# Attention on 32 passes: values of two units weighed in one burst, context laid out transposed

## What was changed

The context arrives transposed: the host hands over a 192 x 8192 array, three loads a pass bring it to `cin` with its channels on the partitions, and ScalarE and VectorE split it from there into the high and low parts of `xt`. The four turns of it a pass on TensorE are gone, and the evictions of the turned x narrow from 512 to 256 columns. Values are weighed for two units (the eight heads of a group, one batch) in one burst at the end of slots 1, 3, 5 and 7, and fill the whole 512 columns of `bank_v`; ScalarE and VectorE take them out in one instruction each. VectorE takes `q00` out one slot sooner, and its second normalisation moves ahead within its slot. The load of the next x and context waits on the split of the context and not on `q00`.

```diff
@@ -111,8 +111,8 @@
         [("o0", PREV)],
         [("k11", CUR), ("q11", CUR), ("f0", EARLIER), ("o1", PREV)],
         [("v10", CUR), ("v11", CUR), ("t0", NEXT), ("t1", NEXT)],
-        [],
-        [("q00", NEXT), ("k00", NEXT), ("q01", NEXT), ("v00", NEXT)],
+        [("q00", NEXT)],
+        [("k00", NEXT), ("q01", NEXT), ("v00", NEXT)],
         [("y0", PREV), ("y1", PREV)],
     ]
     A_EVENTS = [e for slot in A_SLOTS for e in slot]
@@ -124,7 +124,10 @@
     LATE = [("u6", PREV), ("u7", PREV)] + [(f"u{n}", CUR) for n in range(6)]
 
     NEAR = [("u7", PREV)] + [(f"u{n}", CUR) for n in range(7)]
-    LAST = [("u5", PREV), ("u6", PREV), ("u7", PREV)] + [(f"u{n}", CUR) for n in range(5)]
+
+
+    VALUES = {1: ("w3", PREV), 3: ("w0", CUR), 5: ("w1", CUR), 7: ("w2", CUR)}
+    LAST = {0: ("w2", PREV), 2: ("w3", PREV), 4: ("w0", CUR), 6: ("w1", CUR)}
 
     ex = ExitStack()
     with ex:
@@ -228,10 +232,12 @@
             sent = sem("sent")
             a_full, a_done = signal("a_full", A_EVENTS), signal("a_done", A_EVENTS)
             a_hi = signal("a_hi", HI_EVENTS)
+            c_hi, c_lo = signal("c_hi", [("c", NEXT)]), signal("c_lo", [("c", NEXT)])
             s_full, s_low, s_exp = signal("s_full", UNITS), signal("s_low", UNITS), signal("s_exp", UNITS)
             s_inv, s_norm = signal("s_inv", NEAR), signal("s_norm", UNITS)
             t_full, t_copy = signal("t_full", LATE), signal("t_copy", LATE)
-            v_full, v_hi, v_lo = signal("v_full", LATE), signal("v_hi", LATE), signal("v_lo", LAST)
+            v_full, v_hi = (signal(name, list(VALUES.values())) for name in ("v_full", "v_hi"))
+            v_lo = signal("v_lo", list(LAST.values()))
             dve_step = signal("dve_step", [("g_neg", EARLIER)] + [(s, PREV) for s in ("bn2_0", "bn2_1", "agg2", "ln2")])
             route_step = signal("route_step", [(s, EARLIER) for s in (
                 "g_best", "g_sum", "g_where", "g_inv", "g_one", "g_mask", "g_sel", "g_w", "p_pos", "p_one", "p_slot", "slot")])
@@ -296,9 +302,10 @@
                     row = (it + 1) * (2 * P)
                     src = x[bass.ds(row, 2 * P), :].rearrange("(b p) d -> p b d", p=P)
                     sp.dma_start(xin[:, :, :], src).then_inc(x_in, 16)
-                    cs = ctx[bass.ds(row, 2 * P), :].rearrange("(b p) d -> p b d", p=P)
-                    sp.dma_start(cin[:, :, 0:C], cs).then_inc(c_in, 16)
-                    sp.dma_start(cin[:, :, C:2 * P], cs[:, :, P:C]).then_inc(c_in, 16)
+                    cols = bass.ds(row, 2 * P)
+                    sp.dma_start(cin[:, 0, :], ctx[0:P, cols]).then_inc(c_in, 16)
+                    for half in range(2):
+                        sp.dma_start(cin[half * HEAD:(half + 1) * HEAD, 1, :], ctx[P:C, cols]).then_inc(c_in, 16)
 
                 load_x(-1)
                 for n, (sources, hi, _) in enumerate(WEIGHTS):
@@ -315,8 +322,8 @@
                 def body(it):
                     if has(it, NEXT) and not (isinstance(it, int) and it < 0):
 
+                        wait(sp, c_lo, it - 1, "c")
                         wait(sp, ln1_step, it - 1, "ln1")
-                        wait(sp, a_full, it - 1, "q00")
                         load_x(it)
                     if has(it, PREV):
 
@@ -471,8 +478,8 @@
                     src = a_bank(it, name)
                     kind, k = name[0], int(name[-1])
                     if kind == "t":
-                        last = act.activation(xt[0][:, :, k * P:(k + 1) * P],
-                                              src[:, :].rearrange("p (c t) -> p c t", c=DC + 2), ACT.Copy)
+                        last = act.activation(xt[0][:, 0:DC, k * P:(k + 1) * P],
+                                              src[:, 0:D].rearrange("p (c t) -> p c t", c=DC), ACT.Copy)
                     elif kind == "q":
                         last = act.activation(qt[0][:, int(name[1]), 2 * k:2 * k + 2, :],
                                               src[:, :].rearrange("p (c t) -> p c t", c=2), ACT.Copy, scale=-SCALE)
@@ -484,11 +491,11 @@
                                 src[part, :].rearrange("p (c b t) -> p b c t", c=2, b=2), ACT.Copy)
                     last.then_inc(a_hi.sem, 1)
 
-                def hi_out(it, name, n):
+                def hi_out(it, name):
                     wait(act, v_full, it, name)
-                    c = 4 * (n // 4) + 2 * (n % 2)
-                    act.activation(ot[0][:, (n % 4) // 2, c:c + 2, :],
-                                   bank_v[:, 0:2 * P].rearrange("p (c q) -> p c q", c=2), ACT.Copy).then_inc(v_hi.sem, 1)
+                    g, b = int(name[1]) // 2, int(name[1]) % 2
+                    act.activation(ot[0][:, b, 4 * g:4 * g + 4, :],
+                                   bank_v[:, :].rearrange("p (c q) -> p c q", c=4), ACT.Copy).then_inc(v_hi.sem, 1)
 
                 def body(it):
                     for n in range(8):
@@ -507,13 +514,17 @@
                         for name, o in A_SLOTS[n]:
                             if (name, o) in HI_EVENTS and has(it, o):
                                 hi_part(it, name)
+                        if n == 4 and has(it, NEXT):
+
+                            act.wait_ge(c_in, (it + 2) * 48)
+                            act.activation(xt[0][:, DC:, :], cin[:, :, :], ACT.Copy).then_inc(c_hi.sem, 1)
                         if n == 0 and has(it, EARLIER):
 
                             wait(act, dve_step, it - 1, "ln2")
                             act.wait_ge(sent, (it - 2) * 64 + 16)
                             act.activation(rows[:, :, 0:D], xn2[:, :, :], ACT.Copy).then_inc(copied.sem, 1)
-                        if has(it, of):
-                            hi_out(it, late, (n - 2) % 8)
+                        if n in VALUES and has(it, VALUES[n][1]):
+                            hi_out(it, VALUES[n][0])
 
                 iterations(act, body)
 
@@ -554,9 +565,9 @@
                     else:
                         wait(dve, a_full, it, name)
                     if kind == "t":
-                        last = dve.tensor_tensor(xt[1][:, :, k * P:(k + 1) * P],
-                                                 src[:, :].rearrange("p (c t) -> p c t", c=DC + 2),
-                                                 xt[0][:, :, k * P:(k + 1) * P].bitcast(F32), ALU.subtract)
+                        last = dve.tensor_tensor(xt[1][:, 0:DC, k * P:(k + 1) * P],
+                                                 src[:, 0:D].rearrange("p (c t) -> p c t", c=DC),
+                                                 xt[0][:, 0:DC, k * P:(k + 1) * P].bitcast(F32), ALU.subtract)
                     elif kind == "q":
                         g = int(name[1])
                         last = dve.scalar_tensor_tensor(qt[1][:, g, 2 * k:2 * k + 2, :],
@@ -590,13 +601,11 @@
                         last = dve.tensor_tensor(run[:, :], src[:, 2 * E:3 * E], run[:, :], ALU.add)
                     last.then_inc(a_done.sem, 1)
 
-                def low_out(it, name, n):
-                    wait(dve, v_hi, it - 1 if n == 5 else it, name)
-                    c = 4 * (n // 4) + 2 * (n % 2)
-                    dve.tensor_tensor(ot[1][:, (n % 4) // 2, c:c + 2, :],
-                                      bank_v[:, 0:2 * P].rearrange("p (c q) -> p c q", c=2),
-                                      ot[0][:, (n % 4) // 2, c:c + 2, :].bitcast(F32),
-                                      ALU.subtract).then_inc(v_lo.sem, 1)
+                def low_out(it, name):
+                    wait(dve, v_hi, it - 1 if name == "w2" else it, name)
+                    g, b = int(name[1]) // 2, int(name[1]) % 2
+                    dve.tensor_tensor(ot[1][:, b, 4 * g:4 * g + 4, :], bank_v[:, :].rearrange("p (c q) -> p c q", c=4),
+                                      ot[0][:, b, 4 * g:4 * g + 4, :].bitcast(F32), ALU.subtract).then_inc(v_lo.sem, 1)
 
                 def statistics(k, src):
                     for b in range(2):
@@ -678,15 +687,20 @@
                             aggregate(0)
                         if n == 4 and has(it, PREV):
                             aggregate(1)
-                        name, of = LAST[n]
-                        if has(it, of):
-                            low_out(it, name, (n - 3) % 8)
+                        if n == 5 and has(it, PREV):
+                            normalise(it, 1, x1, [xn2[:, b, :] for b in range(2)])
                         made_in = it - 1 if n == 0 else it
-                        for name, of in OUT_SLOTS[n]:
+                        for k, (name, of) in enumerate(OUT_SLOTS[n]):
                             if has(made_in, of):
                                 second_part(made_in, name)
+                            if k == 0 and n in LAST and has(it, LAST[n][1]):
+                                low_out(it, LAST[n][0])
                             if name == "f0" and has(it, EARLIER):
                                 slots_of(it)
```

(48 more changed lines are left out.)

## The program it belongs to

```python
# x: (64, 128, 256), ctx: (64, 128, 192); 16 heads of 64, 8 experts, the best 2 of them taken
x = x + cross_attention(layernorm(x), ctx)   # q = x @ w_q, k = ctx @ w_k, v = ctx @ w_v
                                             # softmax(q k^T * SCALE) v @ w_o + b_o, per batch of 128 tokens
x = x + experts(layernorm(x))                # gate = softmax(x @ gate), best two, weights made to sum to 1
                                             # relu(x @ W1[e] + b1[e]) @ W2[e] + b2[e], summed with the weights
```

## Baseline

| | before |
| --- | --- |
| median of 3 runs | 1788.96 us (1788.36 to 1790.9) |
| the profiled execution's own time | 1789.36 us |
| its span in the profile | 1787.2 us |
| TensorE matmul busy (PE) | 1683.6 us, 94% |
| VectorE busy (DVE) | 1278.0 us, 72% |
| ScalarE busy (ACT) | 1235.5 us, 69% |
| GpSimd busy (POOL) | 768.1 us, 43% |

### Profiler output for the unedited kernel

How to read it: one execution, slowest core, us unless ns; L and a number is a source line. 1 busy time by engine, 2 the same in 40 slices (tenths; PEclk the granted TensorE clock), 3 DMA queues, 4 the chain that set the end, 5 groups by cost and what they waited for, 6 DMA issues and landing times. The chain is left out here.

```text
span 1787.2 us, 45641 instructions
## 1 busy us (share of the span) xinstructions
PE 1683.6 (94%) x14061; PEld 1561.5 (87%) x14062; DVE 1278.0 (72%) x3383; ACT 1235.5 (69%) x3698; POOL 768.1 (43%) x857
## 2 busy tenths in 40 slices
PE   5999999999999999999999999999429999999995
PEld 5898999899999998999988899988329999999995
DVE  5677777777777777777777777776367777777774
ACT  4777777677777677777777777766247777777773
POOL 3233333343443344343344334334324555555555
PEclk8999999999999999999999999999659999999998
DMA  6011111111111111111111111111164555555553
GB/s 198 25 47 38 36 36 36 47 48 47 36 36 36 41 48 53 36 36 36 36 50 56 36 36 36 36 47 34 50 210 79 89 86 86 87 90 86 85 90 48
DMA packets 100941, 105.68 MB, mean 59 GB/s; under 512 B 17105, under 2 KB 93809, under 8 KB 100785
## 3 DMA queue, kind: packets, MB, share of 16 engines
q1 hardware_dynamic: 69712, 63.29, 12.3%
q0 software_dynamic: 26672, 36.27, 12.0%
q10 hardware_dynamic: 4528, 5.77, 1.0%
HBM read 58.22 MB, written 47.07 MB: 59 GB/s over the span
## 5 line engine op out<-in xcount | busy, mean ns | idle before, releaser
L393 POOL TENSOR_TENSOR prob<-prob,inv 128x512 f32<-128x512 f32 x256 | 266.1, 1040 | 722.8 <-DVE inv L547 722.8
L464 ACT ACTIVATE prob<-bank_s,low 128x128 f32<-128x128 f32 x1024 | 362.0, 366 | 191.3 <-DVE low L542 191.3
L542 DVE TENSOR_REDUCE low<-bank_s 128x4 f32<-128x512 f32 x256 | 176.6, 690 | 294.6 <-PE bank_s L713 294.6
L1001 POOL DMA_INDIRECT out<-stage,number x142 | 232.3, 1636 | 54.8 <-issue 54.6
L464 ACT ACTIVATION_READ_ACCUMULATOR prob<-bank_s,low 128x1 f32 x1024 | 208.0, 203 | 0.0
L457 ACT ACTIVATE probt<-bank_t 128x512 f32<-128x512 f32 x256 | 153.1, 598 | 34.3 <-PE bank_t L720 34.2
L570 DVE TENSOR_TENSOR kt_l<-bank_a,kt_h 64x512 fp32r<-64x512 f32 x256 | 174.8, 683 | 1.7
L750 PE MATMUL bank_v<-probt,vv 128*64 128x128 f32 x2048 | 168.8, 286 | 5.1 <-DVE ot_l L596 5.1
L720 PE MATMUL bank_t<-ident,prob 128*128 128x128 f32 x1024 | 168.9, 288 | 4.5 <-POOL prob L393 4.3
L1050 ACT ACTIVATE hidt_h<-stage 128x512 fp32r<-128x512 f32 x142 | 89.8, 633 | 119.8 <-DVE stage L1147 118.3
L490 ACT ACTIVATE ot_h<-bank_v 128x256 fp32r<-128x256 f32 x256 | 98.1, 383 | 105.6 <-PE bank_v L750 101.3
(11 more groups left out here) (195 smaller groups left out, 5691.6 us busy)
## 6 DMA issues: line engine op xcount, KB each, us to landing
stage<-lists SPq DMA_DIRECT2D x71, 265.0 KB, 2.8
xin<-in_x SPq DMA_DIRECT2D x32, 256.0 KB, 2.7
xres<-in_x SPq DMA_DIRECT2D x32, 256.0 KB, 2.8
out<-x SPq DMA_DIRECT2D x32, 256.0 KB, 2.1
cin<-in_ctx SPq DMA_DIRECT2D x32, 192.0 KB, 2.7
stage<-in_W ACTq DMA_DIRECT2D x11, 512.0 KB, 5.0
stage<-in_W SPq DMA_DIRECT2D x5, 512.0 KB, 7.3
out<-stage,number POOLq DMA_INDIRECT x142, 3.9
```

The lines of the kernel that those rows point to most:

```text
L393: pool.tensor_tensor(prob[:, n % 4, :, :], prob[:, n % 4, :, :], wide(inv[:, n % 4, :], P), ALU.mult).then_inc(s_norm.sem, 1)
L464: e = act.activation(prob[:, n % 4, h, :], bank_s[n % 2][:, h * P:(h + 1) * P], ACT.Exp, bias=low[:, n % 4, h:h + 1], scale=-1.0, accum_ou ...
L542: dve.tensor_reduce(low[:, n % 4, :], bank_s[n % 2][:, :].rearrange("p (h k) -> p h k", h=4), AX.X, ALU.min).then_inc(s_low.sem, 1)
L1001: pool.indirect_dma_start(out, bass.IndirectOffsetOnAxis(ap=number[:, u, b:b + 1], axis=0), ysum[:, u, b, :], None, compute_op=ALU.add).th ...
```

## On the chip

New time over old: 0.9741, so faster.

The changed kernel takes 1744.9 us (1743.45 to 1746.11), the kernel before 1789.93 us beside it: a ratio of 0.9741, 95% interval 0.9728 to 0.9753, so 45 us less.

The account below looks back on a forecast made before the run. The prediction took TensorE to bound the attention stage. It summed 1789 - 14 (context transposes) - 22 (joined value bursts) + 3 (query wait) to 1754 us, then put 1757 us since the gap may partly stay; range 1744 to 1775 us.

Parts of the forecast that it names:

- both gains: On TensorE in the attention stage: no context transposes, 14 us less, and value bursts joined from eight to four a pass, 22 us.
- one loss: Fifth slot of a pass: the query product, reached 1.2 us sooner, waits for the turned x, perhaps 3 us in all.
- the second gain: Value products on TensorE in four bursts a pass, not eight, saving a 0.17 us gap each: 22 us in all.
- TensorE sets the time of the attention stage: Attention stage: TensorE busy for all of the 400 us shown, VectorE and ScalarE about 73% of it.
- The context's turns: TensorE: four context transposes a pass, two pairs of 0.22 us, come off; 0.44 us a pass, 14 us over 32 passes.
- The joining: Value bursts on TensorE: joining two pays the idle gap before the following transposes once; 0.68 us a pass, 22 us.
- That the gap may simply move to the slots without values: Transposes in slots without values: the 0.17 us gap may partly stay, the weakest term; forecast put at 1757, not 1754 us.
- The query product right behind the turned x waiting for it: Fifth slot: query product, reached 1.2 us sooner, waits for the turned x, perhaps 0.1 us a pass, 3 us.
- The evictions, counted as nothing because VectorE has slack: VectorE and ScalarE: fewer, wider evictions plus one 512-column split from SBUF each; load about the same, with slack, so nothing.
- The moved evictions, counted as nothing: VectorE's earlier first query eviction and second normalisation: the prediction gave them no term of their own in its sum.
- The way to the other side: TensorE waits in short slots for evictions and softmax on VectorE, fifth slot 1.3 us longer: 1795 us; chance of slower 0.05.

## Looking back

### Why the prediction had both gains right in kind and the second too small

The forecast was 1757 us, 32 us less than before, from two gains and one loss. The change brought 45 us (1789.93 to 1744.9 us). That is at the favourable edge of the range of 1744 to 1775 us: on the 1788.96 us that the prediction started from, the measured ratio of 0.9741 gives 1742.6 us, just past it. The direction, the stage, the engine and both gains were right in kind; the second gain was sized too small, and a wait on VectorE that the change takes away was not seen. The sum also has a slip: 1789 - 14 - 22 + 3 is 1756, not 1754. The main cause, shown by runs: TensorE changes between the 128x128 form of nearly all its matmuls and the 128x64 form of the value matmuls half as often (the first number is the rows, the second the columns that the weights take), and each pair of changes costs about 0.3 us. The kernel with the value bursts split again, four bursts a pass more and everything else as changed, takes 1778.17 us, 33 us more.

- **TensorE sets the time of the attention stage: right.** A pass went from 38.50 to 36.92 us while VectorE was busy 74 and then 76% of the stage and ScalarE 72 and then 74%; making the evictions twice as many again (two of 256 columns in place of one of 512) left the time at 1744.19 us. What VectorE did take from TensorE are three waits of under 0.2 us each, named below.
- **The context's turns, 0.44 us a pass and 14 us: right.** With the context alone laid out transposed the kernel took 1777.18 us against 1791.97 us, 14.8 us less, and a pass 0.43 us less.
- **The joining, 4 x 0.17 = 0.68 us a pass and 22 us: right in kind, the step that was mis-sized.** The prediction counted the one gap that the trace puts in a line of its own, the idle time of the weight loads behind a burst. That gap did go (165 times before, 86 after). But a burst has two more fixed parts, which the timeline shows as distances of starts: it begins 0.21 us after the product ahead, not 0.12, and the turns behind it take 0.41 us, not 0.35. Together 0.09 + 0.15 + 0.06 = 0.30 us, four times 1.20 us a pass where 0.68 was forecast. Splitting the bursts again gave back 1.03 us a pass, and that was net of 0.18 us which the added burst hid elsewhere: (1.03 + 0.18) / 4 = 0.30 us a burst.
- **That the gap may simply move to the slots without values, for which 3 us were held back: wrong.** Behind a 128x128 product the turns of the probabilities begin at the pace of the product, 0.12 us behind its last matmul. What the gap belongs to is the change of form: with value matmuls in the 128x128 form one burst or two a slot made no such difference (1818.92 and 1812.96 us), and late entry, gap and slow turns vanished together. A satisfied semaphore wait in the middle of a burst cost nothing (1743.25 us). In the 128x64 form the first load of a burst starts only with its own matmul, in the 128x128 form one matmul ahead (both at 793.00 us; the load at 823.67 and its matmul at 823.79 us). The Trainium skill names a mechanism (TensorEngine Tiling (Array Packing), Key Properties: "Mode switching requires drain: Changing tiling mode (not just tile) drains the TensorE"). These runs agree, with about 0.3 us for going to the 128x64 form and back; they show the broken stream and its price, not the inside of the engine.
- **The query product right behind the turned x waiting for it, 0.1 us a pass: right, a little small.** The wait costs 0.18 us; with a value burst ahead of it the wait is gone and some 6 us are won, in the pair of kernels whose values are weighed in the 128x128 form (1812.96 us in two bursts a slot, 1818.92 us joined).
- **The evictions, counted as nothing because VectorE has slack: not quite.** In the kernel before, the gate product waited in every pass for VectorE's low part of the key product, beginning 0.20 us behind the product ahead in place of 0.12. In the changed kernel VectorE takes the values out after that key product and not ahead of it, and the wait is gone. That is worth 0.17 us a pass, about 5 us; no run has this order of VectorE alone, so the share is read from the traces and not tested.
- **The moved evictions, counted as nothing: nearly right.** With VectorE taking the first query product out one slot later and normalising at the end of its slot, as before, the kernel took 1747.64 us, 0.15 us a pass more. They avoid a wait of 0.14 us at the first key product of slot 7, counted from 0, which the shorter slots would bring: VectorE would free its bank at 800.19 us and the product begin at 800.25, and the kernel before had no such wait.
- **The way to the other side, TensorE waiting in its short slots for 1.3 us a pass: did not come.** The slots without values are indeed short (3.75 us from scores to scores in slot 6), but the two waits above, one of them avoided, are all that came.

The sum as it should have been, per pass: 0.43 + 4 x 0.30 - 0.18 + 0.17 = 1.62 us, and 1.58 us were measured. About 0.05 us of that is too much because the burst behind the gate product cost less than the other three: without it the turns take 0.39 us there, not 0.35, and its entry was shorter.

### What to carry to other kernels

When matmuls that fill only half of TensorE's columns stand among full ones, count how often the stream goes over to them and back, and join them: here every pair of changes costs some 0.3 us, as much as five of the value matmuls at their mean of 0.055 us. Price a burst by the start of the last instruction ahead, its own start, the start of what follows and the pace after that, and compare each distance with the same neighbours where no burst stands between; the idle row ahead of the turns showed 0.17 of 0.30 us. An engine with slack on the average can still hold up the one that sets the time: look at the order in which it frees the banks. When the engine that sets the time gets faster unevenly from slot to slot, look for the product that now comes before its operand, and put work ahead of it.

### What the runs showed of the hardware that was not expected

- The cost of the change of form has three parts: 0.09 us at the entry, 0.15 us within the burst (0.05 behind its first pair of matmuls, 0.10 at its end), and 0.06 us (turns) to 0.11 us (fp32r products: 0.23 for 0.12) in the first matmuls behind. The idle time at the end of the burst stands in the waits for every burst, that at the entry for one burst in four (22 of 86), the rest never. The third came behind plain waits too (0.22 for 0.12).
- In the 128x64 form, alternating between the two halves of the output partitions, f32 matmuls of 128 moving columns start two at a time, 0.007 us apart, and a pair takes 0.109 us, the time of one matmul in the 128x128 form (0.11 us). So giving up the half-width form costs more (1818.92 us against 1744.9 us) than all its changes do.
- A semaphore wait that was already satisfied cost nothing between matmuls of the same form, in the midst of a burst with a pair every 0.109 us (1.02 us with it and without).
